# Applying a layer's weights one hop earlier in a dense-block graph kernel on one core

## The edit

Turning and multiplying by the weights move from the sums of hop 3 to the rows that hop 2 leaves, scaled by the out-degree, before they are split into parts. Hop 3 then only sums, scales by the in-degree and adds. The bias is added to the residual on VectorE in hop 2, from a copy loaded to all partitions. In the first unit of each hop the products of sources 45 to 48 of the first two tiles come after the other products of these tiles.

```diff
+LATE = 45
...
+        bias = iota_i[:, 0:D].bitcast(F32)
...
+                def turn_nodes(i, b, w):
+                    t = 2 * i + b
+                    pe.wait_ge(d_norm[1], t + 1)
...
+                def first_unit(n, first):
+                    if n > 0:
+                        pe.wait_ge(d_used, UNITS * n - 1)
+                    loaded(n, 0, 0)
+                    if n == 2:
+                        turn_nodes(TRIOS // 2 - 1, 1, 3)
+                        tile_products(n, 0, 0, 0, first, range(first, 15), True)
+                        multiply(TRIOS // 2 - 1, 1, 3)
+                        tile_products(n, 0, 0, 0, first, range(15, LATE), True)
+                        turn_nodes(TRIOS // 2, 0, 1)
+                    else:
+                        tile_products(n, 0, 0, 0, first, range(first, LATE), True)
+                    loaded(n, 0, 1)
+                    if n == 2:
+                        tile_products(n, 0, 0, 1, first, range(first, 15), False)
+                        multiply(TRIOS // 2, 0, 1)
+                        tile_products(n, 0, 0, 1, first, range(15, LATE), False)
+                    else:
+                        tile_products(n, 0, 0, 1, first, range(first, LATE), False)
+                    tile_products(n, 0, 0, 0, first, range(LATE, HI), True)
+                    tile_products(n, 0, 0, 1, first, range(LATE, HI), False)
+                    loaded(n, 0, 2)
+                    tile_products(n, 0, 0, 2, first, range(first, HI), False)
...
+                            tile_products(n, i, b, j, first, range(first, HI), False)
+                            if n == 1 and w == 3:
                                 if j == 0:
                                     turn_nodes(i + (b - 1) // 2, (b - 1) % 2, 3)
-                                if j == min(1, w - 1):
+                                if j == 1:
                                     multiply(i + (b - 1) // 2, (b - 1) % 2, 3)
...
-                turn_nodes(TRIOS // 2, 0, 1)
-                multiply(TRIOS // 2, 0, 1)
...
                 def normalise_x(i, b, w):
                     act.wait_ge(d_rstd[1], 2 * i + b + 1)
+                    if not (type(i) is int and 2 * i + b < 2):
+                        act.wait_ge(d_turn, 2 * i + b - 1)
...
-                        last = act.activation(tile_of(r_sb, i, b, j), tile_of(x_sb, i, b, j), ACT.Copy,
+                        last = act.activation(node[:, b, j, :], tile_of(x_sb, i, b, j), ACT.Copy,
                                               scale=outn[:, bass.ds(3 * (2 * i + b) + j, 1)])
                     last.then_inc(d_norm[1], 1)
...
-                over_units(act, 4, (deviation(1), 0), (normalise_x, 0))
-                over_units(act, 4, (deviation(2), 1), (normalise_y, 1), (leave_turned, 0))
+                over_units(act, 4, (leave_turned, 1), (deviation(1), 0), (normalise_x, 0))
+                over_units(act, 4, (deviation(2), 0), (normalise_y, 0))
...
                 def parts_two(i, b, w):
+                    ve.wait_ge(d_y, 2 * i + b + 1)
...
+                    ve.tensor_copy(first, values)
+                    ve.drain()
+                    ve.tensor_tensor(left, values, first, ALU.subtract).then_inc(d_sum, 1)
+                    ve.drain()
+                    ve.tensor_copy(second, left)
+                    ve.drain()
+                    ve.tensor_tensor(third, left, second, ALU.subtract).then_inc(d_r[2], 1)
                     ve.wait_ge(d_norm[1], 2 * i + b + 1)
-                    into_parts(bass.ds(3 * (2 * i + b), w), w, 0).then_inc(d_r[2], 1)
-
-                def scale_in(i, b, w):
+                    ve.tensor_tensor(tiles_of(x_sb, i, b, w), tiles_of(x_sb, i, b, w),
+                                     bias.unsqueeze(1).to_broadcast([P, w, D]), ALU.add)
+
+                def finish(i, b, w):
                     take_sum(2, i, b, w, agg)
                     if not (type(i) is int and 2 * i + b < 2):
...
+                        ve.wait_ge(d_norm[2], 2 * i + b - 1)
+                    ve.tensor_tensor(v[:, b, 0:w, :], agg[:, b, 0:w, :], spread_over(inn, i, b, w), ALU.mult)
+                    ve.drain()
+                    ve.tensor_tensor(v[:, b, 0:w, :], v[:, b, 0:w, :], tiles_of(x_sb, i, b, w), ALU.add)
                     statistics(2, b, w)
...
                 over_units(ve, 4, (hop_two, 0), (factors(1), 0), (parts_two, 1))
-                over_units(ve, 4, (scale_in, 0), (finish, 1), (factors(2), 1))
+                over_units(ve, 4, (finish, 0), (factors(2), 0))
```

More of the change, by code:

```diff
@@ L1310, in _ @@
                     if p == 0:
-                        pe.wait_ge(s_weights, 16 * (len(loads) - 3))
+                        pe.wait_ge(s_weights, 16 * (len(loads) - 2))
                     else:
@@ L1410, in _, with multiply @@
                 pe.wait_ge(s_copied[SPARSE], BANDS)
+                def turn_nodes(i, b, w):
+                    t = 2 * i + b
+                    pe.wait_ge(d_norm[1], t + 1)
+                    if not (type(i) is int and t == 0):
+                        pe.wait_ge(d_nt, t)
+                    for j in range(w):
+                        m = pe.transpose(dense_turn_ps[:, j * P:(j + 1) * P], node[:, b, j, :], ident[:, :])
+                    m.then_inc(d_turn, 1)
+                def multiply(i, b, w):
+                    t = 2 * i + b
+                    pe.wait_ge(d_nt, t + 1)
+                    if not (type(i) is int and t == 0):
+                        pe.wait_ge(d_sum, t)
+                    for j in range(w):
+                        m = pe.matmul(dense_y_ps[:, j * D:(j + 1) * D], node_t[0:D, b, j * P:(j + 1) * P], W["l3"][0:D, :],
+                                      start=True, stop=True)
+                    m.then_inc(d_y, 1)
@@ new lines, in tile_products @@
+                def tile_products(n, i, b, j, first, sources, named):
+                    t, u, a = 2 * i + b, (n + b) % 2, (n + j) % ABUFS
+                    each = BAND_BLOCKS if n == 0 else 3
+                    for h in sources:
+                        if named and h % each == 0:
+                            pe.wait_ge(d_r[n], h // each + 1)
+                        m = pe.matmul(sum_ps[:, u, j, :], sources_of(adj_in[:, a, :], h),
+                                      r_parts[:, n % 2, h, :, :].rearrange("p k f -> p (k f)"),
+                                      start=h == first, stop=h == HI - 1, skip_group_check=True)
+                    if sources[-1] == HI - 1:
+                        m.then_inc(d_mm, 1)
@@ new lines, in loaded @@
+                def loaded(n, t, j):
+                    pe.wait_ge(d_adj[(n + j) % ABUFS], 16 * (t + (HI * n + j) // 3 + 1))
+                def first_unit(n, first):
[21 more added lines that the diff above has]
+                    tile_products(n, 0, 0, 2, first, range(first, HI), False)
@@ L1411, in _, with unit @@
                 for n in range(SPARSE):
-                    def turn_nodes(i, b, w):
+                    def unit(i, b, w, first=0):
                         t = 2 * i + b
-                        pe.wait_ge(d_node, t + 1)
-                        if not (type(i) is int and t == 0):
-                            pe.wait_ge(d_nt, t)
+                        known = type(i) is int
+                        if known and t == 0:
+                            first_unit(n, first)
+                            return
@@ L1418, in turn_nodes @@
                         for j in range(w):
[L1419 to L1437, removed]
+                            loaded(n, t, j)
                             if j == 0 and not (n == 0 and known and t < 2):
                                 pe.wait_ge(d_used, UNITS * n + t - 1)
[L1440 to L1448, removed]
@@ L1651, in _ @@
                         act.dma_start(W[name][:, :], ap).then_inc(s_weights, 16)
+                act.wait_ge(s_const, 5)
+                act.dma_start(bias, w_l3[D:D + 1, :].to_broadcast([P, D])).then_inc(s_weights, 16)
                 act.wait_ge(s_w_zero, 1)
@@ L2512, in parts_two @@
                 def parts_two(i, b, w):
+                    ve.wait_ge(d_y, 2 * i + b + 1)
+                    tiles = bass.ds(3 * (2 * i + b), w)
+                    values = dense_y_ps.rearrange("p (j f) -> p j f", f=D)[:, 0:w, :]
+                    first, second, third = (r_parts[:, 0, tiles, k, :] for k in range(3))
+                    left = sq[:, 0:w, :]
+                    ve.tensor_copy(first, values)
+                    ve.drain()
+                    ve.tensor_tensor(left, values, first, ALU.subtract).then_inc(d_sum, 1)
@@ L2530, in finish @@
                     statistics(2, b, w)
                 over_units(ve, 4, (hop_one, 0))
+                ve.wait_ge(s_weights, 16 * (len(loads) - 2))
                 over_units(ve, 4, (hop_two, 0), (factors(1), 0), (parts_two, 1))
-                over_units(ve, 4, (scale_in, 0), (finish, 1), (factors(2), 1))
```

(1 more changed line is left out.)

## What the kernel has to compute

```python
# layer 3 (two hops)
norm = deg_inv_sqrt[src] * ew * deg_inv_sqrt[dst]
def hop(h):
    return jax.ops.segment_sum(norm[:, None] * h[src], dst, num_segments=N)
h = x
for _ in range(K_HOPS):
    h = hop(h)
x = _layernorm(x + h, axis=-1)
# layer 4
feat_n = feat * (out_deg ** (-0.5))[:, None]
agg = jax.ops.segment_sum(feat_n[src], dst, num_segments=N)
rst = agg @ weight
rst = rst * (in_deg ** (-0.5))[:, None]
x = _layernorm(x + rst + bias, axis=-1)
```

## The kernel as it stood

| | us |
|---|---|
| median of 3 runs | 4051.38 (4051.37 to 4051.95) |
| the profiled execution's own time | 4054.46 |
| its span | 4052.7 |
| TensorE matmuls busy | 3197.1 |
| of these, the hops' adjacency products (L1444, x6543) | 808.9 |
| VectorE busy | 2483.7 |
| ScalarE busy | 945.5 |

### Profiler output for the unedited kernel

The page is one execution under the profiler, slowest core; times in us unless marked ns, Lnnn a source line. Parts: engine busy times, 40 slices in busy tenths (PEclk is TensorE's granted clock), DMA queues, the critical chain, the costliest instruction groups (busy, mean ns, idle before and its releaser), DMA issues.

```text
span 4052.7 us, 64688 instructions
## 1 busy us (share of the span) xinstructions
PE 3197.1 (79%) x23472; PEld 2532.8 (62%) x23472; DVE 2483.7 (61%) x6350; ACT 945.5 (23%) x2714; POOL 2374.3 (59%) x2521
## 2 busy tenths in 40 slices
PE   3767666666667777776777787888988899999999
PEld 2545444444445555554555555566766799999999
DVE  4867676767558787777785666767767532233111
ACT  0101111111123333333333333333333200111011
POOL 4777777777677777777776777777777500000000
PEclk6988888888788888888888888889999899999999
DMA  6433333233244444444432333334444487777775
GB/s 164 121 85 74 85 76 85 72 87 78 67 107 111 122 114 120 118 116 120 117 113 83 95 90 95 103 116 135 129 134 134 138 276 273 268 269 262 262 263 204
DMA packets 192379, 555.51 MB, mean 137 GB/s; under 512 B 77640, under 2 KB 83243, under 8 KB 172522
## 3 DMA queue, kind: packets, MB, share of 16 engines
q1 hardware_dynamic: 67136, 335.46, 25.7%
q0 software_dynamic: 80432, 124.45, 13.4%
q10 hardware_dynamic: 44538, 92.03, 6.2%
HBM read 455.05 MB, written 96.37 MB: 136 GB/s over the span
## 4 chain that ended last, share of the span: by engine, by line
POOL 46%; PE 27%; issue 18%; DMA 4%; DVE 3%; DVEq 0%; SPq 0%; ACTq 0%; ACT 0%; POOLq 0%
POOL gath L926 46%; PE banks L1444 20%; DMA gath<-table,ids 3%; PE banks L1169 2%; PE banks L1213 2%; PE banks L1166 1%; DVE scan L2254 1%; PE banks L1241 1%; DMA ea_of<-in_ea_t 1%; DVE hot_lo L1913 1%; PE banks L1185 1%; DMA gath<-in_dst_now 0%; DVE hot_hi L1915 0%; DVE back L2259 0%; PE banks L1428 0%
## 5 line engine op out<-in xcount | busy, mean ns | idle before, releaser
L926 POOL DMA_INDIRECT gath<-table,ids x2496 | 2362.9, 947 | 810.5 <-issue 747.6
L2254 DVE TENSOR_TENSOR_SCAN scan<-keep_of,scan,banks 96x512 f32<-96x512 bf16 x414 | 526.6, 1272 | 492.1 <-PE banks L1169 491.1
L1444 PE MATMUL banks<-r_parts,adj_in 128*128 128x288 bf16 x6543 | 808.9, 286 | 5.1 <-DMA adj_in<-adjacency 3.9
L1444 PEld LDWEIGHTS banks<-r_parts,adj_in 128*128 128x128 bf16 x6543 | 802.3, 143 | 7.0 <-issue 4.1
L1166 PE MATMUL banks<-ident,gath 128*96 128x128 f32 x1664 | 286.3, 300 | 551.5 <-issue 263.4
L1213 PE MATMUL banks<-back 128*96 128x104 f32 (+11 forms) x6000 | 675.6, 260 | 5.7 <-DVE back L2438 3.0
L2285 DVE TENSOR_SCALAR hot_key<-banks,key_t 128x392 bf16<-128x392 int16 x1600 | 657.1, 411 | 10.6 <-ACT key_t L1696 5.2
L1213 PEld LDWEIGHTS banks<-back 128*96 128x96 f32 x6000 | 632.2, 174 | 44.8 <-issue 30.2
L1166 PEld LDWEIGHTS banks<-ident,gath 128*96 128x96 f32 x1664 | 194.3, 137 | 615.9 <-issue 331.9
L1241 PE MATMUL banks<-hot_key,hot_src 128*128 128x392 bf16 x1600 | 421.4, 347 | 122.5 <-DVE hot_src L2287 113.7
L1169 PE MATMUL banks<-ea_of,w_edge_of 128*96 128x512 f32 x832 | 489.7, 674 | 0.0
(11 more groups left out here) (177 smaller groups left out, 2334.7 us busy)
## 6 DMA issues: line engine op xcount, KB each, us to landing
adj_in<-adjacency SPq DMA_DIRECT2D x114, 1568.0 KB, 6.5
adjacency<-adj ACTq DMA_DIRECT2D x100, 464.0 KB
gath<-table,ids POOLq DMA_INDIRECT x2496
ea_of<-in_ea_t SPq DMA_DIRECT2D x78, 512.0 KB
keep_of<-keep_max_d SPq DMA_DIRECT2D x52, 768.0 KB, 12.6
adjacency<-adj ACTq DMA_DIRECT2D x100, 320.0 KB
adj_in<-adjacency SPq DMA_DIRECT2D x33, 928.0 KB, 4.7
ahead_of<-adjacency SPq DMA_DIRECT2D x33, 640.0 KB, 4.5
```

The lines of the kernel that those rows point to most:

```text
L926: pool.indirect_dma_start(gath[:, b, t, :], None, tables[p][:, :], bass.IndirectOffsetOnAxis(ap=ids[:, 1, n:n + 1], axis=0),).then_inc(s_g ...
L1444: m = pe.matmul(sum_ps[:, u, j, :], sources_of(adj_in[:, a, :], h), r_parts[:, n % 2, h, :, :].rearrange("p k f -> p (k f)"), start=h == f ...
L2254: ve.tensor_tensor_scan(scan[0:D, b, at:at + Q], keep_of[:, i % 2, CHUNK * b + at:CHUNK * b + at + Q], turn_ps[q % 2], start, ALU.min, ALU ...
```

## Measured

New time over old: 1.0044, so close to no change.

The kernel after takes 4070.58 us (median of 8 runs, 4068.46 to 4076.25) against 4051.87 us (median of 8, 4050.58 to 4057.78) for the kernel before in the same comparison: 18.7 us more, a ratio of 1.0044 with a 95% interval of 1.0033 to 1.0054. The profiled executions have spans of 4072.6 and 4052.7 us. The forecast was 4066 us with a range of 4057 to 4073.

A forecast was written before the change was run, and what follows sets the result against it. The prediction took TensorE, running adjacency products back to back, to bound the three sparse hops. It summed 4051.4 + 21 (waits in hop 2) - 5.7 (tail) to about 4067 us, and predicted 4066 us, range 4057 to 4073.

The forecast's parts named there:

- the wait in hop 2: Hop 2: TensorE asks for the turn 5.80 us after the reduction, rows take 7.15; 15 units, an estimated 21 us more.
- The moved work: Hops 3 and 2: the change moves 0.98 us of turning and multiplying per unit into hop 2, by itself even.
- The tail: End of kernel: turn, copy and multiplication leave the last chain; last store 3.6 us after the sums, not 9.30; 5.7 saved.
- The joint of hops 2 and 3: Start of hop 3: unit 15's turn waits as long, much like the wait the late sources remove; about even.
- The forecast's other side: Hop 2: rows arrive before TensorE asks, so only the tail counts; about 4046 us. Faster by over 0.2%: chance 0.08.

## Review

### Why the prediction was right

**The main cause is the wait in hop 2.** The prediction was that TensorE would reach the turn of the previous unit's rows 5.80 us after that unit's reduction, while the rows are ready only after 7.15 us, and would idle about 1.35 us in each of 15 units, 21 us with the restarts. The trace shows waits of 1.30 us in the eleven looped units, released by ScalarE's scaling of the rows, and units of 20.49 us against 18.98 for the same work without the wait. With the turn and the multiplication behind it one tile later in TensorE's queue, and nothing else changed, the kernel took 4051.89 us with a ratio to the kernel before of 0.9997, and the 15 units of hop 2 lost 20.3 us. With two elementwise operations left out of the chain, 1.19 us of it, each looped unit got 1.19 us shorter. With the turn asked for 2.94 us earlier the wait grew from 1.30 to 4.23 us. Chain and place in the queue are thus the two ends of one wait, each shown by moving it alone. The Trainium skill, TensorE: Matmul & The Clock Gate, Step-by-step: what each phase is for, says that matmuls stay in program order and only weight loads are pulled ahead; the trace agrees, as none of the next tile's products ran in the 1.30 us, though they followed the turn without a wait, and with the turn one tile later they ran in that place.

**The moved work is even, as forecast.** The turns and multiplications cost 0.98 us per unit in hop 3 before. In hop 2 they cost the same 0.98 us per looped unit, and 14.9 us over 15 units once the wait is taken away, and hop 3 got 14.1 us shorter.

**The tail was right.** Forecast was a gain of 5.7 us. From the last reduction to the last store it is 3.02 us after and 9.10 before, a gain of 6.1 us: the turn, the copy, the multiplication and the late finish are gone.

**The joint of hops 2 and 3 was about even, as forecast.** The kernel before lost 1.2 us there in two waits for the last unit's parts. The late sources (45 to 48, whose products now come after the others of the first two tiles) remove them, and the turn of unit 15 waits 1.43 us in their place; with the turns and multiplications of the last two units the stretch is 1.27 us longer.

**What was left out.** The forecast put no price on the late sources in hop 1, where the kernel before had no wait between its units that they could hide. They cost 1.4 us in the trace, because the first tile holds its adjacency buffer longer and the next unit's load is issued 8.64 instead of 5.77 us after the hop's first product. With them taken out of hops 1 and 2 the second unit went from 12.21 back to 10.66 us. The sum of the forecast was +15 us and the measured time +18.7; this term and the joint are 2.6 us of the difference in the traces, the other stretches a few tenths. That makes +17.7 us from the first product of hop 1 on; the last microsecond has no cause that the traces show. The hops also started 2.25 us later in that trace, but kernels with the same code ahead of the hops start them anywhere from 3219.1 to 3224.2 us, so this is not put down to the change.

**The forecast's other side left out the same costs.** It said that without the wait only the tail would count and the kernel would take about 4046 us, 5.7 less than before. The kernel with the turn one tile later has no wait in hop 2, and its ratio to the kernel before is 0.9997 (0.9987 to 1.0007): the late sources in hop 1 (2.4 us in that trace), the joint (1.3 us) and the first units of hops 2 and 3 (1.1 us) took most of the tail's 6.1 us. The later turn together with the old order of the sources in hop 1 was not run.

**One size was right on average only, and that is luck.** The wait was read from one unit of the loop and taken for all 15, with next to nothing for the restart. The four units outside the loops take 19.96 to 20.04 us, the eleven others 20.49, that is 1.0 and 1.5 us over the 18.98 without a wait; 0.2 us of the 1.5 is the restart. From reduction to scaled rows it is 6.70 us in one of the former (3478.78 to 3485.48) and 7.15 in the latter, VectorE showing idle times of 0.16 to 0.18 us between its elementwise operations in the loop, where outside it shows none that the trace lists:

```profile
3478.78 1.06 DVE L2534 TENSOR_REDUCE v<-banks 128x288 f32<-128x864 f32 x1 [15.47 <-PE banks L1441]
3479.93 0.46 DVE L2548 TENSOR_TENSOR v<-v,r_sb 128x288 f32<-128x288 f32 x1
3480.46 0.46 DVE L2550 TENSOR_TENSOR v<-v,norms 128x288 f32<-128x288 f32 x1
...
3484.57 0.91 ACT L1881 ACTIVATE node<-x_sb,norms 128x96 f32<-128x96 f32 x3
...
3485.60 0.53 PE L1420 MATMUL banks<-ident,node 128*96 128x128 f32 x3 [0.85 <-ACT node L1881]
```

4 x 1.0 + 11 x 1.5 is 20.5 us, where the forecast had 15 x 1.4 = 21.

### What to carry to other kernels

When work is moved to an earlier stage of the engine that bounds the kernel, its own cost is the small question: ask when its operand is ready there, counted from the same event, and how much of the engine's own work stands in its queue before it. Here 7.15 us against 5.80 us cost 20 us where the shorter tail had won 6, and one tile more in between took the 20 us back, which brought the kernel level with the one before, not ahead of it. A reordering that gives a dependency more time also keeps a buffer longer; look at which load waits for that buffer.

### What was not expected of the hardware

The cost of an idle stretch of TensorE jumps. With waits of 1.3 us in every unit of 20 us the granted clock stayed at 1.00 over all of hop 2, and a wait cost little more than itself. With waits of 4.23 us the granted clock fell to 0.50 (1.2 GHz instead of 2.4) in every unit, and TensorE worked at it for some 3.2 us in one unit and 5.5 us in the next before it was 1.00 again; this took 31 us beside the 43.6 us of longer waits, and the kernel with the turn 2.94 us earlier took 4145.75 us where 4114 had been expected. The first wait for the rows in that kernel's hop 2 was shorter, and the clock fell there too:

```profile
3456.01 3.29 PE L1441 MATMUL banks<-r_parts,adj_in 128*128 128x288 bf16 x25 [0.99 <-DMA adj_in<-adjacency]
3461.79 0.70 PE L1420 MATMUL banks<-ident,node 128*96 128x128 f32 x3 [2.49 <-ACT node L1883]
```

By stretches of half a microsecond (us, then the busy us of each engine from TensorE on, then the granted clock, the DMA share and GB/s):

```profile
3461.50:3462.00 0.50, 0.21 (x2) 0.21 (x3) 0.00 (x0) 0.24 (x1) 0.00 (x0) 1.00 0.30 126
3462.00:3462.50 0.50, 0.50 (x4) 0.40 (x3) 0.00 (x0) 0.00 (x0) 0.00 (x0) 0.52 0.24 100
...
3465.00:3465.50 0.50, 0.50 (x4) 0.34 (x3) 0.00 (x0) 0.00 (x0) 0.00 (x0) 0.56 0.00 0
3465.50:3466.00 0.50, 0.50 (x6) 0.50 (x5) 0.00 (x0) 0.00 (x0) 0.00 (x0) 1.00 0.00 0
```

Here the clock fell after a wait of 2.49 us, which followed one of 0.99 us for the adjacency and 3.3 us of products. No wait between 1.4 and 2.5 us was run in this place, and none of 2.5 us by itself. The Trainium skill, TensorE: Matmul & The Clock Gate, What's actually happening, describes two levels of this clock, set by how busy the engine has been; both are seen here.
